# Top-two expert gates: from the input stage into the attention loop, head by head

## The chip, the cores and the metric

The kernel runs on one core of a Trainium2 chip. The metric is device time in microseconds (us), the median of the runs shown, lower being better. Five engines work side by side and wait for each other by semaphores: TensorE (PE; its weight loads are shown as PEld), VectorE (DVE), ScalarE (ACT), GpSimd (POOL) and SyncE (SP), which issues most DMAs.

## The reference, cut to what matters

The model has four layers over 32 sequences of 128 tokens, 256 wide: cross attention, an attention with experts (here), cross attention, and a feed-forward network with experts. The expert attention has 8 heads of 128, and for each head 8 value experts and 8 output experts. Two routers give each token a weight for each expert of each head, and only the best two count:

```
def gate(x, w):                        # w: 64 x 256, 8 experts for each of 8 heads
    probs = sigmoid(einsum('bsd,ed->bse', x, w).reshape(B, S, 8, 8))
    vals, idx = top_k(probs, 2)
    vals = vals / clip(vals.sum(-1), 1e-9) * route_scale
    return (one_hot(idx, 8) * vals[..., None]).sum(-2)
gate_v, gate_o = gate(x, sel_v_w), gate(x, sel_o_w)
v   = einsum('bshep,bshe->bhsp', x @ v_w, gate_v)          # weighted sum of 8 value experts
att = softmax(q @ k.T / sqrt(128));  ctx = att @ v
out = einsum('bshep,hepd->bsd', ctx * gate_o, o_w)         # weighted sum of 8 output experts
x   = x + out                                              # x in is layer-normed ahead of all this
```

All experts are computed here, and the gates, mostly zero, weight their results.

## The kernel before, in words

Everything lies with tokens on the 128 partitions, one block being one sequence. Two functions matter.

`expert_inputs` (lines 481 to 750) prepares the 32 blocks once. For each block VectorE normalises it (L611), TensorE transposes it (L538), ScalarE makes a rounded copy and a full copy (L574, L575), GpSimd takes their difference as the low part (L693), TensorE multiplies the parts by the router weights (the logits, L548), ScalarE takes exp of the negated logits (L581), and VectorE adds one (L616). That is 1 / sigmoid, kept in `gate` (128 numbers a token: 64 for values, 64 for outputs). SyncE stores both parts to HBM (L738) and, behind block 11's store, reads the first two groups back (L744). ScalarE and GpSimd split the first head's weights in two halves of four pieces in between (L598, L713). Two buffers of each kind let two blocks be under way.

For each group of 4 blocks, `link` (L618 to 663) finds the two smallest of 8 in all 8 heads and both routers by a chain of 16 VectorE operations, each waiting for the one before: minimum, mark, break ties by rank, take it out, the same again, reciprocals, sum, weights. They work on 64 rows of 8 (512 numbers a partition) or on the 64 or 128 results. The links of group g - 1 are written between the steps of group g, four to a block; those of the last group come at the end. GpSimd then multiplies the two marks by their weights and adds them into `gate` (L699, L702).

`expert_attention` (lines 759 to 1118) loops over 8 heads and, in each, over 8 groups of 4 blocks; VectorE, ScalarE, GpSimd and SyncE run these as an outer loop over pairs of heads with an inner loop over pairs of groups for each head of the pair (`groups`, L828). TensorE's order is written out in a group (L1080 to 1111): projections q and k (L1034); eight value units of 512 columns (two a block, L1045), with scores (L1054), transposes (L1059) and mixes (L1065) between them; sixteen output units (L1073). Results go to six PSUM buffers for units and two for all else. A unit's buffer is free when VectorE has added up the unit six before (`e_ready`, L1018).

VectorE's group (L960 to 1006) copies the group's gates of this head into `gv` and `go` (L963), then goes over the eight value units: ahead of units 0, 1, 4 and 5 it takes the maximum of a block's scores (L970), then it does four multiply-adds from PSUM (L983, L986). GpSimd adds the two halves of a block's sum (L924) once VectorE has its two units. Behind the units come a reciprocal (L990), the scaled output gates (L993) and 24 updates of X from PSUM (L1004); ScalarE and GpSimd do the last output unit of each block (L910, L933, L939). ScalarE's exponentials (L897) wait for the maxima.

Of the kernel before, what the change touches and what calls it, by code (L numbers as in the profile page):

```python
# [14 lines left out]
P = 128  # L15
# [459 lines left out]
GB = 4  # L475
# [5 lines left out]
def expert_inputs(nc, X, mv, rstd, const, selw, rsc, gate, xs_dram, xg, raw, W0, hw_dram, keep):  # L481
# [9 lines left out]
    R = GB * 2 * SH  # L491
    LINKS = 4 * GB
    with ExitStack() as ctx:
# [3 lines left out]
        def sem(name):  # L497
            return keep.enter_context(nc.semaphore(n + name))
# [6 lines left out]
        left = sb("left", [P, R, SE])  # L505
        mark = [[sb(f"mark{u}{k}", [P, R, SE]) for k in range(2)] for u in range(2)]
        two = sb("two", [P, 2, R])
        one, total = sb("one", [P, R]), sb("total", [P, R])
        weight = [sb(f"weight{u}", [P, 2, R]) for u in range(2)]
        rank = const["rank"][:, None, :].to_broadcast([P, R, SE])  # L510
# [5 lines left out]
        chained = sem("chained")  # L516
        held, raw_in, w0h_done, w0l_done = sem("held"), sem("raw_in"), sem("w0h_done"), sem("w0l_done")
        weighted, taken = sem("weighted"), sem("taken")
# [4 lines left out]
        def wide(x):  # L523
            return x[:, :, None].to_broadcast([P, R, SE])

        def piece(g):
            return slice(g * PIECE, (g + 1) * PIECE)

        def rows(g):

            return gate[:, bass.ds(g * GB, GB), :].rearrange("p b (r e) -> p (b r) e", e=SE)
# [71 lines left out]
        def _(dve):  # L603
            dve.sem_inc(chained, 1)
# [13 lines left out]
            def link(g, u, k):  # L618


                first, second = mark[u][0][:], mark[u][1][:]
                if k == 0:
                    dve.wait_ge(g_done, (g + 1) * GB)
                    dve.wait_ge(weighted, (g + 1) * 3)
                dve.wait_ge(chained, g * LINKS + k + 1)
                if k == 0:
                    dve.sem_inc(held, 1)
                    ins = nc.vector.tensor_reduce(two[:, 0, :], rows(g), AX_X, ALU.min)
                elif k == 1:
                    ins = nc.vector.tensor_tensor(first, rows(g), wide(two[:, 0, :]), ALU.is_equal)  # L630
                elif k == 2:

                    ins = nc.vector.tensor_tensor(first, first, rank, ALU.mult)
                elif k == 3:
                    ins = nc.vector.tensor_reduce(one[:], first, AX_X, ALU.max)
                elif k == 4:
                    ins = nc.vector.tensor_tensor(first, first, wide(one), ALU.is_equal)
                elif k == 5:

                    ins = nc.vector.scalar_tensor_tensor(out=left[:], in0=first, scalar=TAKE_OUT, in1=rows(g), op0=ALU.mult, op1=ALU.add)  # L640
                elif k == 6:
                    ins = nc.vector.tensor_reduce(two[:, 1, :], left[:], AX_X, ALU.min)
                elif k == 7:
                    ins = nc.vector.tensor_tensor(second, left[:], wide(two[:, 1, :]), ALU.is_equal)
                elif k == 8:
                    ins = nc.vector.tensor_tensor(second, second, rank, ALU.mult)
                elif k == 9:
                    ins = nc.vector.tensor_reduce(one[:], second, AX_X, ALU.max)
                elif k == 10:
                    ins = nc.vector.tensor_tensor(second, second, wide(one), ALU.is_equal)  # L650
                elif k == 11:

                    ins = nc.vector.reciprocal(two[:], two[:])
                elif k == 12:
                    ins = nc.vector.tensor_tensor(total[:], two[:, 0, :], two[:, 1, :], ALU.add)
                elif k == 13:
                    ins = nc.vector.tensor_scalar(total[:], total[:], 1e-9, None, ALU.max)
                elif k == 14:
                    ins = nc.vector.reciprocal(one[:], total[:])
                else:  # L660
                    ins = nc.vector.scalar_tensor_tensor(out=weight[u][:], in0=one[:, None, :].to_broadcast([P, 2, R]), scalar=rsc[:, 0:1],
                                                         in1=two[:], op0=ALU.mult, op1=ALU.mult)
                ins.then_inc(chained, 1)

            def group(g, u):

                for j in range(GB):
                    if not isinstance(g, int) or g >= 1:
                        link(g - 1, 1 - u, 4 * j)
                    one_more(g * GB + j, j % 2)  # L670
                    if not isinstance(g, int) or g >= 1:
                        link(g - 1, 1 - u, 4 * j + 1)
                    if not isinstance(g, int) or g < NG - 1:
                        normalise(g * GB + j + 4, j % 2)
                    if not isinstance(g, int) or g >= 1:
                        link(g - 1, 1 - u, 4 * j + 2)
                        link(g - 1, 1 - u, 4 * j + 3)
# [12 lines left out]
        def _(pool):  # L690
# [4 lines left out]
            def weigh(g, u):  # L695

                pool.wait_ge(chained, (g + 1) * LINKS + 1)
                for k in range(2):
                    nc.gpsimd.tensor_tensor(mark[u][k][:], mark[u][k][:], wide(weight[u][:, k, :]), ALU.mult).then_inc(weighted, 1)  # L699
                pool.wait_ge(weighted, (g + 2) * 3 + 2)  # L700
                pool.sem_inc(taken, 1)
                nc.gpsimd.tensor_tensor(rows(g), mark[u][0][:], mark[u][1][:], ALU.add).then_inc(weighted, 1)  # L702
# [12 lines left out]
            pool.sem_inc(weighted, 2 * 3)  # L715
# [9 lines left out]
            weigh(NG - 2, 0)  # L725
            weigh(NG - 1, 1)
            pool.wait_ge(w0l_done, NG)
            pool.wait_ge(weighted, (NG + 2) * 3)
# [24 lines left out]

HW_Q, HW_K, HW_V, HW_O = 0, KC * SP, 2 * KC * SP, 2 * KC * SP + KC * SE * SP
HW = HW_O + SE * D
PIECE = HW // NG


def expert_attention(nc, X, gate, const, xs, raw, W0, hw_dram, xs_dram, keep):

# [20 lines left out]
    with ExitStack() as ctx:  # L781
# [174 lines left out]
        def _(dve):  # L956
# [977 lines left out]
```

## Time and profile before

| | |
|---|---|
| median of 3 runs | 3450.81 us (3449.37 to 3452.25) |
| profiled execution, span | 3452.6 us |
| busy: PE, PEld | 3049.9 us (88%), 2585.8 us (75%) |
| busy: DVE, ACT, POOL | 2267.1 us (66%), 1474.9 us (43%), 1521.4 us (44%) |
| mean granted clock of TensorE | 0.940 |
| input stage, expert attention | from about 430 us, from about 573 us, to about 2316 us |

Of the profiled execution nothing is shown but the span, from its first to its last instruction. A row of the timeline has the start (us from the span's start), the length in us, the engine, the line, the operation, output <- inputs, shape and count, and in brackets how long the engine stood idle before it and what ended that. A row of the table by stretches has the stretch, its length, for PE, PEld, DVE, ACT and POOL the busy us and (the count of instructions), then the granted clock (1.00 is 2.4 GHz, 0.50 is 1.2 GHz), the DMA engines' busy share, and GB/s. A row on one line has the count and ns (least/median/most). A row of DMA issues ends with KB each and the median us from issue to landing. A row of waits has who waited for whom, the sum in us, how often, and the longest. Matmul ends are modelled.

### The profile page before, as it was taken

The numbers are of one execution on the slowest core, as the hardware profiler recorded it, in microseconds if no ns is written. First come the engines' busy times: TensorE is split into PE (matmuls) and PEld (weight loads), VectorE is DVE, ScalarE is ACT, GpSimd is POOL, SyncE is SP. The second block draws the span as 40 slices with busy tenths as digits, with TensorE's granted clock in tenths as the row PEclk, the third lists the DMA queues.
The fourth block names the chain that finished last, engine by engine and source line by source line (L and its number), as shares of the span: only waits on it lengthen the run. The fifth ranks groups of instructions, "written<-read, shape, count | busy, mean of one in ns | idle before, by whom it ended". The sixth has DMA issues, their size and how long they took to land. (4 is left out here: it accounts for less than half of the span.)

```text
span 3452.6 us, 69573 instructions
## 1 busy us (share of the span) xinstructions
PE 3049.9 (88%) x18532; PEld 2585.8 (75%) x18532; DVE 2267.1 (66%) x6386; ACT 1474.9 (43%) x5204; POOL 1521.4 (44%) x1920
## 2 busy tenths in 40 slices
PE   5899755999999999999999999986888877999980
PEld 4777644888888888888888888865777677999980
DVE  4555487777777777777777777775777665554534
ACT  4878631333333333333333333325888613333320
POOL 3544454333444333444333444333444405665657
PEclk9999956999999999999999999998999958999995
DMA  2000031111122211122111122111000013222214
GB/s 81 11 11 12 8 122 51 68 68 68 67 77 81 68 67 67 67 80 78 67 67 67 68 86 72 67 64 41 11 11 11 14 41 95 75 80 74 80 42 144
DMA packets 113897, 209.74 MB, mean 61 GB/s; under 512 B 10690, under 2 KB 41668, under 8 KB 113220
## 3 DMA queue, kind: packets, MB, share of 16 engines
q1 hardware_dynamic: 106244, 188.56, 16.0%
q0 software_dynamic: 6912, 18.88, 2.0%
q8 instruction: 51, 0.84, 0.1%
q14 instruction: 114, 0.93, 0.1%
q10 hardware_dynamic: 576, 0.53, 0.1%
HBM read 142.91 MB, written 27.27 MB: 49 GB/s over the span
## 5 line engine op out<-in xcount | busy, mean ns | idle before, releaser
L1004 DVE SCALAR_TENSOR_TENSOR X<-ea_psE,ea_gn,X 128x256 f32 x1536 | 613.5, 475 | 73.3 <-PE ea_psE L1073 45.8
L986 DVE SCALAR_TENSOR_TENSOR raw<-ea_psE,ea_gv,raw 128x128 f32<-128x128 f32 x1536 | 441.5, 343 | 71.4 <-PE ea_psE L1045 70.2
L319 POOL TENSOR_TENSOR x_pr<-x_pr,x_rr 128x512 f32<-128x512 f32 x256 | 276.4, 1083 | 406.7 <-DVE x_rr L382 403.8
L924 POOL TENSOR_TENSOR raw<-raw 128x128 f32<-128x128 f32 x256 | 118.1, 461 | 669.7 <-DVE raw L986 669.7
L1045 PE MATMUL ea_psE<-ea_W,xs 128*128 128x512 f32 x1536 | 407.7, 405 | 0.0
L1045 PE MATMUL ea_psE<-W,xs 128*128 128x512 f32 x1536 | 407.6, 405 | 0.0
L1073 PE MATMUL ea_psE<-W,ea_cs 128*128 128x512 f32 x1536 | 379.8, 400 | 0.0
L1073 PE MATMUL ea_psE<-ea_W,ea_cs 128*128 128x512 f32 x1536 | 379.8, 400 | 0.0
L910 ACT ACTIVATE raw<-ea_psE,ea_gn 128x256 f32<-128x256 f32 x512 | 201.0, 475 | 332.3 <-PE ea_psE L1073 332.3
L1073 PEld LDWEIGHTS ea_psE<-W,ea_cs 128*128 128x128 f32 x1536 | 281.0, 188 | 64.2
L1073 PEld LDWEIGHTS ea_psE<-ea_W,ea_cs 128*128 128x128 f32 x1536 | 281.0, 188 | 64.2
L1045 PEld LDWEIGHTS ea_psE<-ea_W,xs 128*128 128x128 f32 x1536 | 272.1, 189 | 49.8
L1045 PEld LDWEIGHTS ea_psE<-W,xs 128*128 128x128 f32 x1536 | 272.1, 189 | 49.8
L933 POOL TENSOR_TENSOR raw<-raw 128x256 f32<-128x256 f32 x256 | 189.7, 741 | 171.7 <-ACT raw L910 171.7
L1556 ACT ACTIVATE ff_hw<-ff_psH,ff_b1s 128x256 f32<-128x256 f32 x320 | 134.4, 472 | 279.2 <-PE ff_psH L1511 256.7
L1592 POOL TENSOR_TENSOR ff_hs<-ff_hw,ff_hs 128x512 fp32r<-128x512 f32 x160 | 231.3, 1464 | 44.0 <-DVE ff_hs L1616 43.2
L897 ACT ACTIVATE ea_pr<-ea_psM,ea_nm 128x128 f32<-128x128 f32 x256 | 94.2, 368 | 330.8 <-DVE ea_nm L970 330.8
L1511 PE MATMUL ff_psH<-ff_xs,ff_W 128*128 128x256 f32 x1920 | 228.0, 279 | 3.6 <-issue 3.6
L970 DVE TENSOR_REDUCE ea_nm<-ea_psM 128x1 f32<-128x128 f32 x256 | 74.5, 291 | 238.6 <-PE ea_psM L1054 236.8
L1525 PE MATMUL ff_psY<-ff_W,ff_hs 128*128 128x256 f32 x1920 | 230.1, 280 | 0.0
L1511 PEld LDWEIGHTS ff_psH<-ff_xs,ff_W 128*128 128x128 f32 x1920 | 224.3, 190 | 4.0 <-issue 4.0
L1616 DVE CAST ff_hs<-ff_hw 128x512 fp32r<-128x512 f32 x160 | 148.4, 946 | 116.3 <-ACT ff_hw L1556 116.3
(185 smaller groups left out, 5915.8 us busy)
## 6 DMA issues: line engine op xcount, KB each, us to landing
xs<-xs_dram SPq DMA_DIRECT2D x66, 1024.0 KB, 5.8
ea_stage<-in_hw SPq DMA_DIRECT2D x64, 288.0 KB, 5.5
ea_W<-ea_split SPq DMA_DIRECT2D x64, 288.0 KB, 2.5
W<-ea_split SPq DMA_DIRECT2D x64, 288.0 KB, 2.6
ff_stage<-in_fw SPq DMA_DIRECT2D x32, 512.0 KB, 4.1
y_dram<-ff_yr SPq DMA_DIRECT2D x40, 256.0 KB
x_cT<-in_ctxT SPq DMA_DIRECT2D x64, 128.0 KB, 2.1
xs_dram<-ei_xs SPq DMA_DIRECT2D x32, 256.0 KB, 2.0
```

Source lines behind the costliest of these rows:

```text
L319: nc.gpsimd.tensor_tensor(pr[u][:, q], pr[u][:, q], rr[u][:, q, :, None].to_broadcast([P, HQ, T]), ALU.mult).then_inc(pn_ready, 1)
L910: nc.scalar.activation(sc[b][e], psE[:, out_unit[b, LAST] % NK, e * D:(e + 1) * D], ACT.Copy, scale=gn[:, b, 2 * LAST + e:2 * LAST + e + 1 ...
L933: nc.gpsimd.tensor_tensor(sc[b][0], sc[b][0], sc[b][1], ALU.add).then_inc(paired, 1)
L986: ins = nc.vector.scalar_tensor_tensor(out=acc, in0=src, scalar=w, in1=acc, op0=ALU.mult, op1=ALU.add)
L1004: nc.vector.scalar_tensor_tensor(out=xb, in0=src, scalar=gn[:, b, 2 * j + e:2 * j + e + 1], in1=xb, op0=ALU.mult, op1=ALU.add).then_inc(ad ...
L1045: ins = nc.tensor.matmul(out, xs[u][:, b, px, c, :], W[s][pw][:, col:col + 512], start=(k == 0), stop=(k == len(PARTS) * KC - 1))
L1073: ins = nc.tensor.matmul(out, cs[b][pc][:], W[s][pw][:, col:col + 512], start=(k == 0), stop=(k == len(PARTS) - 1))
L1511: ins = nc.tensor.matmul(psH[:, q, c2, :], W[s][pw][:, c * FF + f * P:c * FF + (f + 1) * P], xs[u][px][:, c, :], start=(k == 0), stop=(k = ...
L1525: ins = nc.tensor.matmul(psY[:, u, t, :], hs[u][ph][:, f, t * P:(t + 1) * P], W[s][pw][:, col:col + D], start=(k == 0), stop=(k == FC * le ...
L1556: ins = nc.scalar.activation(hw[q][:, c2, :], psH[:, q, c2, :], ACT.Gelu_apprx_tanh, bias=b1s[s][:, f:f + 1])
L1592: nc.gpsimd.tensor_tensor(hs[u][1][:, part, :], hw[q][:], hs[u][0][:, part, :].bitcast(F32), ALU.subtract).then_inc(hl_done, 1)
L1616: nc.vector.tensor_copy(hs[u][0][:, q * HP:(q + 1) * HP, :], hw[q][:]).then_inc(hh_done, 1)
```

## The change

The chain and its marks leave `expert_inputs`: no links on VectorE, no weighing on GpSimd, and `gate` keeps 1 + exp. A new class `Gates` computes one head's gates, of both routers and all 32 blocks (again 64 rows of 8), by 20 links on VectorE: a copy that gathers the head's numbers, the 16 as before, and the three that GpSimd did. They go into one of two tiles `G`. The 20 links of head 0 run ahead of the loop. Those of head h + 1 are spread over groups 0 to 6 of head h, one each ahead of value units 2, 4 and 6 (the last head computes head 0's again, which nobody reads). VectorE's eight groups of a head are written out for both heads of a pair, with one loop over the pairs left around them; the copies `gv` and `go` are gone, and the group's operations read `G`. The other engines' programs in `expert_attention` stay.

```
@@ expert_inputs, VectorE
-            group(0, 0)
-            with dve.Fori(0, NG // 2 - 1) as k:
-                group(k * 2 + 1, 1)
-                group(k * 2 + 2, 0)
-            group(NG - 1, 1)
-            for k in range(LINKS):
-                link(NG - 1, 1, k)
+            with dve.Fori(0, NB // 2 - 2) as k:
+                for u in range(2):
+                    one_more(k * 2 + u, u)
+                    normalise(k * 2 + 4 + u, u)
+            for b in range(NB - 4, NB):
+                one_more(b, b % 2)
+            dve.wait_ge(g_done, NB)
@@ expert_inputs, GpSimd
-            def weigh(g, u):
...
-                    if j == 1 and not (isinstance(g, int) and g < 2):
-                        weigh(g - 2, u)
@@ new
+LINKS = 20
+class Gates:
...
+    def link(self, dve, k, h, s, base):
...
+        dve.wait_ge(self.chained, base + k)
+        if k == 0:
+            src = self.gate[:].rearrange("p b (k c) -> p b k c", k=2)[:, :, :, bass.ds(h * SE, SE)]
+            ins = nc.vector.tensor_scalar(vals.rearrange("p (b k) e -> p b k e", k=2), src, 1.0, None, ALU.mult)
+        elif k == 1:
+            ins = nc.vector.tensor_reduce(two[:, 0, :], vals, AX_X, ALU.min)
+        elif k == 2:
+            ins = nc.vector.tensor_tensor(first, vals, wide(two[:, 0, :]), ALU.is_equal)
...
+        elif k == 17:
+            ins = nc.vector.tensor_tensor(first, first, wide(weight[:, 0, :]), ALU.mult)
+        elif k == 18:
+            ins = nc.vector.tensor_tensor(second, second, wide(weight[:, 1, :]), ALU.mult)
+        else:
+            ins = nc.vector.tensor_tensor(self.G[s][:], first, second, ALU.add)
+        ins.then_inc(self.chained, 1)
@@ expert_attention, VectorE
-            def body(n, h, g, s, u):
-
-                for k, dst in ((0, gv), (1, go)):
-                    ins = nc.vector.tensor_scalar(dst[u][:], gate[:, bass.ds(g * GB, GB), bass.ds(k * SH * SE + h * SE, SE)], 1.0, None, ALU.mult)
-                ins.then_inc(gates_in, 1)
-                dve.wait_ge(gates_in, n + 1)
+            def links(h, after, s, unit, g):
+
+                if unit in (2, 4, 6):
+                    k = 3 * g + (unit - 2) // 2
+                    if k < LINKS:
+                        gates.link(dve, k, after, 1 - s, (h + 1) * LINKS)
+
+            def body(n, h, after, g, s):
+                dve.wait_ge(gates.chained, (h + 1) * LINKS)
...
                             scores_max(scores_at[unit])
+                        links(h, after, s, unit, g)
                         dve.wait_ge(e_done, n * NU + unit + 1)
...
-                            w = gv[u][:, b, j * (SE // 2) + e:j * (SE // 2) + e + 1]
+                            w = gates.of(s, g * GB + b, 0)[:, j * (SE // 2) + e:j * (SE // 2) + e + 1]
...
-            groups(dve, body)
+            for k in range(LINKS):
+                gates.link(dve, k, 0, 0, 0)
+            with dve.Fori(0, SH // 2) as hh:
+                for s in range(2):
+                    h = hh * 2 + s
+                    after = dve.snap((h + 1) % SH)
+                    for g in range(NG):
+                        body(h * NG + g, h, after, g, s)
```

## Rows read from the trace of the kernel before

**Rows 1.** Table by stretches, input stage and expert attention; columns as above.
```profile
451.00:500.00 49.00, 23.27 (x98) 19.61 (x97) 47.08 (x73) 13.19 (x41) 27.84 (x26) 0.50 0.30 108
...
552.00:573.30 21.30, 0.00 (x0) 0.00 (x0) 15.47 (x28) 0.00 (x0) 7.41 (x6) 0.50 0.00 0
...
627.00:2316.00 1689.00, 1689.00 (x7947) 1385.17 (x7946) 1253.18 (x3975) 591.31 (x1923) 675.06 (x1055) 1.00 0.21 72
```

**Rows 2.** Timeline, input stage: logits of blocks 2 and 6, GpSimd's split.
```profile
443.04 1.54 PE L548 MATMUL ei_psL<-ei_ws,ei_xs 128*128 128x128 f32 x6 [5.93 <-POOL ei_xs L693]
...
450.55 1.54 PE L548 MATMUL ei_psL<-ei_ws,ei_xs 128*128 128x128 f32 x6 [0.15 <-POOL ei_xs L693]
...
451.86 6.39 POOL L713 TENSOR_TENSOR W<-raw,W 128x576 fp32r<-128x576 f32 x4
...
458.21 0.78 POOL L693 TENSOR_TENSOR ei_xs<-ei_xf,ei_xs 128x256 fp32r<-128x256 f32 x1
```

**Rows 3.** Timeline, input stage: the read-back of two groups, and what waits behind.
```profile
473.40 0.96 SPq L744 DMA_DIRECT2D xs<-xs_dram  x2
...
483.02 0.38 ACT L574 ACTIVATE ei_xs<-ei_psX 128x256 fp32r<-128x256 f32 x1 [6.91 <-DMA xs_dram<-ei_xs]
...
485.03 1.54 PE L548 MATMUL ei_psL<-ei_ws,ei_xs 128*128 128x128 f32 x6 [5.00 <-POOL ei_xs L693]
```

**Rows 4.** Timeline of VectorE: the last group's chain of 16 links, cut.
```profile
557.04 0.69 DVE L628 TENSOR_REDUCE ei_two<-gate 128x64 f32<-128x512 f32 x1 [0.26 <-DVE ei_weight L661]
...
558.52 1.45 DVE L633 TENSOR_TENSOR ei_mark<-ei_mark,consts 128x512 f32<-128x512 f32 x1
...
563.12 0.69 DVE L644 TENSOR_TENSOR ei_mark<-ei_left,ei_two 128x512 f32<-128x512 f32 x1
...
568.08 0.35 DVE L661 SCALAR_TENSOR_TENSOR ei_weight<-ei_one,rsc,ei_two 128x128 f32<-128x128 f32 x1
```

**Rows 5.** Timeline, from the last exponential to the attention's first transpose.
```profile
551.72 0.28 ACT L581 ACTIVATE ei_ex<-ei_psL 128x128 f32<-128x128 f32 x1 [1.00 <-PE ei_psL L548]
...
570.79 1.26 POOL L702 TENSOR_TENSOR gate<-ei_mark 128x512 f32<-128x512 f32 x1 [0.18 <-POOL ei_mark L699]
...
573.48 4.38 PE L1034 MATMUL ea_psM<-xs,W 128*128 128x512 f32 x12 [21.80 <-SPq L852]
...
579.48 0.29 DVE L970 TENSOR_REDUCE ea_nm<-ea_psM 128x1 f32<-128x128 f32 x1 [5.80 <-PE ea_psM L1054]
...
580.07 0.19 ACT L897 ACTIVATION_READ_ACCUMULATOR ea_pr<-ea_psM,ea_nm 128x1 f32 x1
...
582.05 0.14 PEld L1059 LDWEIGHTS ea_psM<-consts,ea_pr 128*128 128x128 f32 x1
```

**Rows 6.** Timeline of one steady group: VectorE's gaps, updates of X, TensorE's long run.
```profile
611.27 1.12 DVE L986 SCALAR_TENSOR_TENSOR raw<-ea_psE,ea_gv,raw 128x128 f32<-128x128 f32 x4 [0.46 <-PE ea_psE L1045]
...
613.12 0.29 DVE L970 TENSOR_REDUCE ea_nm<-ea_psM 128x1 f32<-128x128 f32 x1 [0.72 <-PE ea_psM L1054]
...
614.73 0.29 DVE L970 TENSOR_REDUCE ea_nm<-ea_psM 128x1 f32<-128x128 f32 x1 [0.29 <-PE ea_psM L1054]
...
617.95 1.13 DVE L986 SCALAR_TENSOR_TENSOR raw<-ea_psE,ea_gv,raw 128x128 f32<-128x128 f32 x4 [0.69 <-PE ea_psE L1045]
...
620.09 4.79 DVE L1004 SCALAR_TENSOR_TENSOR X<-ea_psE,ea_gn,X 128x256 f32 x12 [0.43 <-DVE ea_gn L993]
...
620.88 8.23 PEld L1073 LDWEIGHTS ea_psE<-W,ea_cs 128*128 128x128 f32 x36
```

**Rows 7.** Waits of the whole span: VectorE at a group's start.
```profile
DVE ea_gv L963 <- issue: 53.2, 15, 3.9
```

**Rows 8.** One line's instructions (L633, input stage), and two rows of the page.
```profile
L633 DVE TENSOR_TENSOR ei_mark<-ei_mark,consts x8: 678/1207/1634, 450.5 to 558.5; 128x512 f32<-128x512 f32 x8
...
L924 POOL TENSOR_TENSOR raw<-raw 128x128 f32<-128x128 f32 x256 | 118.1, 461 | 669.7 <-DVE raw L986 669.7
...
xs_dram<-ei_xs SPq DMA_DIRECT2D x32, 256.0 KB, 2.0
```

More of the change, by code:

```diff
@@ L478, with expert_inputs @@
 PARTS = ((0, 0), (0, 1), (1, 0))
-def expert_inputs(nc, X, mv, rstd, const, selw, rsc, gate, xs_dram, xg, raw, W0, hw_dram, keep):
+def expert_inputs(nc, X, mv, rstd, const, selw, gate, xs_dram, xg, raw, W0, hw_dram, keep):
     n = "ei_"
     NL = 2 * SH * SE
-    R = GB * 2 * SH
-    LINKS = 4 * GB
     with ExitStack() as ctx:
@@ L504, in expert_inputs @@
         ws = sb("ws", [P, 2, KC, NL], F32R)
[L505 to L510, printed above, removed]
         psX = [ctx.enter_context(nc.psum_tensor(n + f"psX{u}", [P, 512], F32)) for u in range(2)]
@@ L515, in expert_inputs @@
         l_done, e_done, g_done = sem("l_done"), sem("e_done"), sem("g_done")
-        chained = sem("chained")
-        held, raw_in, w0h_done, w0l_done = sem("held"), sem("raw_in"), sem("w0h_done"), sem("w0l_done")
-        weighted, taken = sem("weighted"), sem("taken")
+        raw_in, w0h_done, w0l_done = sem("raw_in"), sem("w0h_done"), sem("w0l_done")
         xs_out = [sem(f"xs_out{u}") for u in range(2)]
@@ L521, in expert_inputs @@
         block = ctx.enter_context(nc.Block())
-        def wide(x):
-            return x[:, :, None].to_broadcast([P, R, SE])
         def piece(g):
             return slice(g * PIECE, (g + 1) * PIECE)
-        def rows(g):
-            return gate[:, bass.ds(g * GB, GB), :].rearrange("p b (r e) -> p (b r) e", e=SE)
         @block.tensor
@@ L616, in one_more @@
                 nc.vector.tensor_scalar(row(gate, b), ex[u][:], 1.0, None, ALU.add).then_inc(g_done, 1)
[L618 to L677, printed above, removed]
@@ L693, in low @@
                 nc.gpsimd.tensor_tensor(xs[u][:, 1], xf[u][:], xs[u][:, 0].bitcast(F32), ALU.subtract).then_inc(xl_done, 1)
-            def weigh(g, u):
[L697 to L702, printed above, removed]
             def group(g, u):
@@ L768, in expert_attention @@
+def expert_attention(nc, X, gate, const, rsc, xs, raw, W0, hw_dram, xs_dram, keep):
     n = "ea_"
@@ L800, in expert_attention @@
         qT, kT = cut(GB * T), cut(GB * T)
-        gv, go = [sb(f"gv{u}", [P, GB, SE]) for u in range(2)], [sb(f"go{u}", [P, GB, SE]) for u in range(2)]
+        gates = Gates(nc, gate, const, rsc, sb, sem("chained"))
         gn = sb("gn", [P, GB, SE])
@@ L819, in expert_attention @@
         added = sem("added")
-        gates_in = sem("gates_in")
         nm_done, rr_done, gn_done = sem("nm_done"), sem("rr_done"), sem("gn_done")
@@ L1866, in build @@
             with Signals(nc) as signals:
-                expert_inputs(nc, X, mv, rstd, const, selw, rsc, gate, xs_dram, xs, raw, W0, io["hw"], signals)
-                expert_attention(nc, X, gate, const, xs, raw, W0, io["hw"], xs_dram, signals)
+                expert_inputs(nc, X, mv, rstd, const, selw, gate, xs_dram, xs, raw, W0, io["hw"], signals)
+                expert_attention(nc, X, gate, const, rsc, xs, raw, W0, io["hw"], xs_dram, signals)
         statistics(nc, "ln2_", X, mv, keep)
```

54 lines of the change are left out of this document (47 added, 7 removed).

## The prediction

> **What bounds the kernel now.** I read the busy table by slices first: the change touches only the stages between 430 and 2316 us, so everything outside is left as it is. Then the table by stretches [rows 1]. In the attention stage (627 to 2316) TensorE is busy for 1689.00 of 1689.00 us at the full granted clock, while VectorE has 1253 us of work: the 64 groups, (2316 - 573.5) / 64 = 27.2 us each, are TensorE's, and VectorE has a quarter of each free. In the input stage it is the other way round: from 451 to 500 VectorE is busy for 47.08 of 49 us and TensorE for about half, at the lower of its two clock levels (0.50, 1.2 GHz); and from 552 to 573.3 TensorE does nothing at all. So the same work, VectorE's top-two chain, sits on the path in one stage and would sit in a gap in the other. The timeline of both stages gives the rest: how fast the input stage goes where the chain doesn't slow it [rows 2, 3], what the chain costs alone [rows 4], what stands between the last logits and TensorE's first projection [rows 5], and how wide VectorE's gaps in a group are [rows 6].
>
> **Input stage: what goes.** 8 x 16 links leave VectorE, 8 x 3 operations leave GpSimd. What is late next is the loop logits, exponential, the two copies, GpSimd's low part, logits of the next block but one. The timeline shows it almost free of the chain (one link of it begun) from block 2 to block 6: logits at 443.04 and 450.55, two pairs of blocks, 3.75 us a pair, and the last thing waited for is GpSimd's low part, not VectorE [rows 2]. I take 3.75 us for every pair and keep the three interruptions, which are not VectorE's:
> - Up to block 8 nothing changes: its low part starts at 458.21, behind the four weight pieces that GpSimd splits from 451.86 for 6.39 us [rows 2]. Its logits start about 459.1; block 12's at 459.1 + 2 x 3.75 = 466.6.
> - The read-back of two groups waits for block 11's store, about 464.5 + 2.0 us of landing [rows 8] = 466.5. Before, ScalarE's next copy ran 483.02 - 473.40 = 9.6 us behind that issue, held by a store queued behind it, and logits followed 2.0 us later [rows 3]. So block 14's logits come at 466.5 + 9.6 + 2.0 = 478.1. This cost was partly under the chain before and is now all visible.
> - Block 22: + 4 x 3.75 = 493.1, block 23's 1.6 later; then GpSimd's other four pieces, 6.4, and a low part, 0.8: block 24's logits at 501.9. Block 30: + 11.25 = 513.1; block 31's end near 516.3, its gate and the last store's landing near 516.9.
> Before, the last exponential began at 551.72, yet the stage ended with GpSimd's last gate operation at 570.79 + 1.26 = 572.05, and TensorE's first matmul came at 573.48, 1.4 later [rows 5]. Now 516.9 + 1.4 = 518.3: **55 us less**. Bounds: at the least the tail alone goes (572.05 - 552.0 = 20 us); at the most the read-back costs nothing extra, 61 us.
>
> **The first chain, now ahead of the attention loop.** 20 links in a row: 16 of them took 568.08 + 0.35 - 557.04 = 11.4 us, of which about 1 us was waiting beside GpSimd (one took 1.45 and not 0.69) [rows 4]; GpSimd is idle here, so 10.4. Three more on 512 elements at 0.73 make 2.2, and the gathering copy lies between 0.2 and 0.7, taken at 0.45, as the nearest row with that many elements is a 512-element operation of 0.69 that reads two inputs [rows 4]. Sum 13 us. TensorE doesn't wait for it; it starts its projections at once, and needs the first maximum from VectorE 579.48 - 573.48 = 6.0 us later. So the maximum is 7.0 us late; the transpose behind it had 582.05 - (580.07 + 0.19) = 1.8 us to spare [rows 5], so TensorE stops for 5.2, and VectorE's backlog of two units adds under 1. I take **6 us**; 5 to 8.5, the upper end if the granted clock falls back to 0.50 in the gap.
>
> **20 links in each head's groups 0 to 6.** Per group three links (two in group 6, none in 7), ahead of value units 2, 4 and 6. Queued behind each on VectorE are the multiply-adds of that unit and, one unit on, the next maximum; ScalarE's exponentials, GpSimd's sums of values and TensorE's transposes wait for those. The gaps in a steady group are 0.46 us ahead of unit 3, 0.72 us ahead of the third maximum, 0.29 ahead of the fourth and 0.69 ahead of the last unit [rows 6].
> - Link 1 (0.73) is absorbed: unit 2 starts late, but those 0.46 and 0.72 swallow it.
> - Link 2 (0.73) finds 0.29, so the fourth maximum is 0.44 late; ScalarE's release reaches TensorE about 0.1 late.
> - Link 3 (0.73) finds 0.69: 0.44 + 0.73 - 0.69 = 0.48 late at the start of the 24 updates of X, otherwise at 620.09. The sixth output unit after the start of TensorE's long run, 620.88 + 6 x 3 x 8.23 / 36 = 625.0, waits for the twelfth update, 620.09 + 4.79 = 624.88 [rows 6]: 0.12 to spare, so TensorE is some 0.35 late. The second batch starts from TensorE and takes up the rest.
> Groups 0 to 3 have three long links: 4 x 8 x 0.35 = 11 us. Group 4 (one long reciprocal, two short ones), 5 and 6 fit or lose 0.1: 1 us. **12 us**. Bounds: 0 if the gaps hold all of it; 13 x 8 = 104 if every link lengthened the path by its whole length. I take the sum over the gaps, since TensorE and VectorE both have these rows.
>
> **Edits at nothing.** The two gate copies at a group's start go (they lay in a 3 us gap, under TensorE's projections). The written-out groups replace VectorE's inner loops, at whose returns VectorE stood 3.5 us, 15 times, waiting for nothing shown [rows 7]: TensorE was busy without a break through all of these [rows 1], so removing them earns nothing, and the three returns of the outer loop left cost nothing by the same cover. If that cover is gone, each costs up to 3.5.
>
> **Sum.** -55 + 6 + 12 = -37. From the profiled span, 3452.6, that is 3415.6; the runs' median is 3450.81, 1.8 under it (nothing beside the span is shown of the profiled execution): **3414 us**.
>
> **A rule weighed.** An operation with two inputs from SBUF took 678 ns alone, 1207 in the median and up to 1634 beside GpSimd [rows 8]. The Trainium skill (SBUF — State Buffer, "Who interferes with whom") says that a VectorE instruction with two SBUF inputs and a GpSimd instruction that reads SBUF exclude each other, whoever issues first keeping the port for the whole instruction. By that rule links 1 and 3 meet GpSimd's sum of values, and the order decides. In my sum VectorE is first, since that sum waits for VectorE's last multiply-add and the link doesn't; the other order is the second rival.
>
> **Rivals.**
> 1. *The input stage gains less.* For: the 3.75 us stand on two pairs only, and GpSimd's splits can still hold VectorE's normalising. Against: in those pairs the wait is GpSimd's. At 4.75 us a pair over the nine pairs stepped by 3.75 above it is 9 us less, 3423; at 5.75, 3432. Still faster.
> 2. *GpSimd gets the port first.* Two links a group then wait 0.46 us for its sum [rows 8] in 32 groups: 2 x 0.46 x 32 = 29 us, 3443. For: the two start within 0.1 us of each other. Against: the link has no wait.
> 3. *VectorE becomes the bound of the value part* (slower). The gaps were what let TensorE run through; if a late maximum delays exponential, transpose, sum and the next maximum in turn, each link adds itself: 104 in place of 12, 3414 + 92 = 3506. It decides from a loss of 49 us, 1.5 us in each of 32 groups. For: 2.2 us of links against 1.7 us of gaps. Against: six PSUM buffers and 0.7 to 1.8 us between results and their use.
> 4. *Straight-line code is fetched late* (slower). VectorE's loop is four times as long; a 3.5 us stand once a group inside the value part, less 1 us of gap, is 2.5 x 64 = 160 us: 3574. Against: all 15 stands are at a loop's return, none inside a body [rows 7].
>
> **Chances.** Forecast (3403 to 3423) 0.58; rival 1 0.19; rival 2 0.09; rival 3 0.08; rival 4 0.04; 0.02 for more than I see. 0.2% is 7 us, about what a measurement of this kernel can tell from no change. Faster by more than that: the forecast, rival 1, half of rival 2, and the rest, 0.83; within it 0.05; slower 0.12. The range holds the forecast, rival 1 and the start of rival 2: 3402 to 3440.
>
> **What would show it.** Right: the first projection near 518, VectorE idle for half of the input stage, TensorE without work for 5 to 8 us in the first group only, periods of 27.5 us in groups 0 to 3 of a head and 27.2 in group 7. Wrong: pairs above 4 us apart, value-part waits of TensorE on VectorE near 1 us, links of 1.1 us, or VectorE standing inside a group with nothing awaited.

## The result, and the profile after

The changed kernel takes 3395.7 us in the median (3391.8 to 3399.3, four runs) against 3451.2 (3449.4 to 3452.3) before: a ratio of 0.984 (95% interval 0.982 to 0.985), 55 us less. The forecast was 37 us less; the time lies 18 us under it and below the forecast range. The direction and both large terms came out; the term of 12 us for the links within the groups did not, and it is most of the miss.

The two profiled spans, 3452.6 and 3390.4, differ by 62.2 us. From the first rows of each stage (a group's period, here and below, is the time from its first projection to the next group's):

| stretch | before | after | difference |
|---|---|---|---|
| ahead of the input stage (its first VectorE operation) | 430.39 | 427.96 | -2.4 |
| input stage, up to the first projection | 143.09 | 84.79 | **-58.3** |
| first group of the attention | 28.70 | 34.01 | **+5.3** |
| the next 62 groups | 1686.81 | 1687.16 | **+0.35** |
| from the last group's start to the end | 1163.61 | 1156.48 | -7.1 |

The first and nearly all of the last stretch are code that the change doesn't touch. In the twelve profiles of this study the last stretch takes 1154.6 to 1163.6 us, and that of before is the longest of them; the kernel before with only VectorE's loop written out has 1158.7. So I count its 7 us as scatter, one profile a kernel, and not as the change's.

**Input stage.** Table by stretches of the changed kernel (columns as ahead of the prediction):

```profile
451.00:500.00 49.00, 32.73 (x146) 28.86 (x144) 19.28 (x38) 18.98 (x61) 22.76 (x26) 0.50 0.39 139
...
537.00:2250.00 1713.00, 1713.00 (x8059) 1404.38 (x8058) 1317.42 (x4060) 600.13 (x1951) 710.32 (x1070) 1.00 0.21 72
```

VectorE is busy for 19 of 49 us where it was for 47 [rows 1], and TensorE gets through 146 matmuls there, not 98. In the attention VectorE has more work than before and TensorE still has none of the time free. Timeline of the changed kernel's input stage, several engines in order of time, cut:

```profile
444.01 1.54 PE L531 MATMUL ei_psL<-ei_ws,ei_xs 128*128 128x128 f32 x6
...
447.77 1.54 PE L531 MATMUL ei_psL<-ei_ws,ei_xs 128*128 128x128 f32 x6
...
449.08 5.53 POOL L623 TENSOR_TENSOR W<-raw,W 128x576 fp32r<-128x576 f32 x4
...
455.42 1.53 PE L531 MATMUL ei_psL<-ei_ws,ei_xs 128*128 128x128 f32 x6 [4.05 <-POOL ei_xs L614]
...
462.78 0.95 SPq L650 DMA_DIRECT2D xs<-xs_dram  x2
...
472.23 0.38 ACT L557 ACTIVATE ei_xs<-ei_psX 128x256 fp32r<-128x256 f32 x1 [7.37 <-DMA xs_dram<-ei_xs]
...
473.82 1.53 PE L531 MATMUL ei_psL<-ei_ws,ei_xs 128*128 128x128 f32 x6 [7.29 <-POOL ei_xs L614]
...
496.48 1.54 PE L531 MATMUL ei_psL<-ei_ws,ei_xs 128*128 128x128 f32 x6 [4.06 <-POOL ei_xs L614]
...
510.70 0.28 ACT L564 ACTIVATE ei_ex<-ei_psL 128x128 f32<-128x128 f32 x1 [1.14 <-PE ei_psL L531]
...
512.75 5.06 PE L1026 MATMUL ea_psM<-xs,W 128*128 128x512 f32 x12 [2.09 <-SPq L832]
```

A pair of blocks takes 447.77 - 444.01 = 3.76 us, and this holds for every pair that nothing interrupts. The three interruptions kept in the forecast are there: the first lump of weight pieces, the read-back (9.5 us from its issue to ScalarE's next copy, taken at 9.6), and the second lump. The lumps are shorter than before, 5.53 us against 6.39 [rows 2]. The first projection follows the last exponential by 2.05 us; before it was 21.8 [rows 5].

**First group.** Timeline of the changed kernel, VectorE and the weight loads, cut:

```profile
511.86 0.43 DVE L697 TENSOR_SCALAR ea_vals<-gate 128x512 f32<-128x512 f32 x1 [0.62 <-PEq L491]
...
513.04 0.69 DVE L701 TENSOR_TENSOR ea_first<-ea_vals,ea_two 128x512 f32<-128x512 f32 x1
513.76 0.69 DVE L703 TENSOR_TENSOR ea_first<-ea_first,consts 128x512 f32<-128x512 f32 x1
...
525.02 0.29 DVE L953 TENSOR_REDUCE ea_nm<-ea_psM 128x1 f32<-128x128 f32 x1
...
525.91 0.14 PEld L1051 LDWEIGHTS ea_psM<-consts,ea_pr 128*128 128x128 f32 x1 [3.92 <-ACT ea_pr L877]
...
528.37 0.30 PEld L1057 LDWEIGHTS ea_psM<-ea_pT,raw 128*128 128x128 f32 x2 [0.99 <-POOL raw L904]
```

The chain takes 13.0 us (the estimate was 13), links that depend on each other start 0.72 us apart, and TensorE stands 3.92 + 0.99 = 4.9 us.

**Groups with links.** Timeline of VectorE in a steady group with three full links (the group's first projection and the second block's mix are TensorE's):

```profile
954.94 2.88 PE L1026 MATMUL ea_psM<-xs,W 128*128 128x512 f32 x12
...
966.08 0.68 DVE L699 TENSOR_REDUCE ea_two<-ea_vals 128x64 f32<-128x512 f32 x1
966.68 0.60 DVE L967 TENSOR_SCALAR raw<-ea_psE,ea_G 128x128 f32<-128x128 f32 x2
...
967.71 0.28 DVE L953 TENSOR_REDUCE ea_nm<-ea_psM 128x1 f32<-128x128 f32 x1
...
968.29 0.19 ACT L877 ACTIVATION_READ_ACCUMULATOR ea_pr<-ea_psM,ea_nm 128x1 f32 x1
...
968.68 0.30 PEld L1057 LDWEIGHTS ea_psM<-ea_pT,raw 128*128 128x128 f32 x2
...
968.94 0.68 DVE L701 TENSOR_TENSOR ea_first<-ea_vals,ea_two 128x512 f32<-128x512 f32 x1
969.54 0.60 DVE L967 TENSOR_SCALAR raw<-ea_psE,ea_G 128x128 f32<-128x128 f32 x2
970.06 1.76 DVE L970 SCALAR_TENSOR_TENSOR raw<-ea_psE,ea_G,raw 128x128 f32<-128x128 f32 x6
...
972.73 4.79 DVE L989 SCALAR_TENSOR_TENSOR X<-ea_psE,ea_gn,X 128x256 f32<-128x256 f32 x12 [0.31 <-DVE ea_gn L978]
```

And the same in group 7 of head 0, which has no link:

```profile
710.00 2.88 PE L1026 MATMUL ea_psM<-xs,W 128*128 128x512 f32 x12
...
721.66 0.60 DVE L970 SCALAR_TENSOR_TENSOR raw<-ea_psE,ea_G,raw 128x128 f32<-128x128 f32 x2
722.55 0.29 DVE L953 TENSOR_REDUCE ea_nm<-ea_psM 128x1 f32<-128x128 f32 x1 [0.29 <-PE ea_psM L1046]
722.76 1.11 DVE L970 SCALAR_TENSOR_TENSOR raw<-ea_psE,ea_G,raw 128x128 f32<-128x128 f32 x4
723.94 0.61 DVE L967 TENSOR_SCALAR raw<-ea_psE,ea_G 128x128 f32<-128x128 f32 x2
724.47 0.60 DVE L970 SCALAR_TENSOR_TENSOR raw<-ea_psE,ea_G,raw 128x128 f32<-128x128 f32 x2
725.76 1.12 DVE L970 SCALAR_TENSOR_TENSOR raw<-ea_psE,ea_G,raw 128x128 f32<-128x128 f32 x4 [0.69 <-PE ea_psE L1037]
...
727.78 4.79 DVE L989 SCALAR_TENSOR_TENSOR X<-ea_psE,ea_gn,X 128x256 f32<-128x256 f32 x12 [0.31 <-DVE ea_gn L978]
```

Count from each group's first projection. The fourth maximum starts at 12.77 with links and 12.55 without: 0.22 us late, not 0.44. The updates of X start at 17.79 and 17.78: not late at all. A link is 0.68 us long, but the next operation on VectorE starts 0.60 behind the link's start (966.08 to 966.68, 968.94 to 969.54). The forecast had taken 0.73, the step of a chain in which each link waits for the one before.

The room, too, is wider than the printed idle time. A multiply-add is 0.34 us long, but the next one starts 0.26 behind its start. Counted from start to start, VectorE is free in the group without links for 722.55 - (721.66 + 2 x 0.26) = 0.37 us ahead of the fourth maximum, where 0.29 is printed; for 0.15 ahead of unit 6 (723.94), where nothing is; and for 0.78 ahead of unit 7 (725.76), where 0.69 is.

Every group's period is 27.20 to 27.21, links or not; only the first group of every second head (numbers 8, 24, 40 and 56 of the 64, which lie inside the body of the loop that is left, not at its return) is 0.08 longer, and together these make the 0.35 us of the table. There X's first update starts 0.66 us behind the gates and not 0.31; no row tells the cause.

### The profile page after: what moved, and what is told of

It reads as the page before. It is cut to its first block and busy times, and to the rows that moved or that the text cites. A ratio compares the mean times of both kernels' runs of the same rounds, so it can differ in the third digit from the quotient of the medians.

```text
span 3390.4 us, 68996 instructions
## 1 busy us (share of the span) xinstructions
PE 3041.6 (90%) x18532; PEld 2580.2 (76%) x18532; DVE 2239.2 (66%) x6310; ACT 1474.3 (43%) x5204; POOL 1511.5 (45%) x1896
## 3 DMA queue, kind: packets, MB, share of 16 engines
q0 software_dynamic: 6912, 18.88, 2.0%
## 5 line engine op out<-in xcount | busy, mean ns | idle before, releaser
L989 DVE SCALAR_TENSOR_TENSOR X<-ea_psE,ea_gn,X 128x256 f32<-128x256 f32 x1536 | 613.7, 475 | 65.6 <-PE ea_psE L1065 47.1
L970 DVE SCALAR_TENSOR_TENSOR raw<-ea_psE,ea_G,raw 128x128 f32<-128x128 f32 x1536 | 439.7, 342 | 28.6 <-PE ea_psE L1037 25.6
L904 POOL TENSOR_TENSOR raw<-raw 128x128 f32<-128x128 f32 x256 | 146.3, 571 | 667.3 <-DVE raw L970 667.3
```

The source lines that it names most:

```text
L904: nc.gpsimd.tensor_tensor(vv[b], va[b][0], va[b][1], ALU.add).then_inc(v_done, 1)
L970: ins = nc.vector.scalar_tensor_tensor(out=acc, in0=src, scalar=w, in1=acc, op0=ALU.mult, op1=ALU.add)
L989: nc.vector.scalar_tensor_tensor(out=xb, in0=src, scalar=gn[:, b, 2 * j + e:2 * j + e + 1], in1=xb, op0=ALU.mult, op1=ALU.add).then_inc(ad ...
```

## The experiments

**The written-out code alone.** Kernel before, with this in place of `groups(dve, body)`:

```
+            with dve.Fori(0, SH // 2) as hh:
+                for s in range(2):
+                    for g in range(NG):
+                        body(hh * (2 * NG) + s * NG + g, hh * 2 + s, g, s, g % 2)
```

> The kernel before, with VectorE's eight groups of a head written out and nothing else changed (its copies of the gates stay at the head of each group). Theory (a link fits into the waits that VectorE has, and the written-out code by itself gives nothing): the groups' period stays at 27.2 us and the time at the 3451 of before, within 1 us; only X's first update starts about 0.1 us nearer to its wait's end. Rival (the links did cost about the 12 us that I predicted, and the written-out code gave as much back): the period falls by about 0.2 us and the time is about 12 us under before, 3439.

Measured: 3453.1 against 3452.7, ratio 1.000 (0.999 to 1.001). Periods 27.20 to 27.24, but 27.3 in the third group of every second head: its 62 groups take 1687.17 us, as much as the changed kernel's (1687.16), with no link in them. X's first update starts 0.31 us behind the gates, not 0.43 [rows 6]. Written-out code earns nothing, and no gain of it hides a cost of the links.

**The input stage alone.** Kernel before, with `expert_inputs` of the changed kernel.

> The kernel before with the changed input stage alone: the gate stage writes 1 + exp(-logit) and nothing more, and the expert attention of before takes these numbers as they stand for its gates; the choice of the two best gates is left out everywhere. Theory: the stage is 58 us shorter, as in the two traces, all of it from the links of the gate chains and their weighing on GpSimd that left it, and the attention takes what it took before (first group 28.7, then 27.2 us): 3451 - 58 = 3393 if the code behind it runs as before, 3384 if the 9.6 us that the changed kernel is also shorter behind the expert attention come with the shorter stage. Rival (part of the 58 us comes from the attention's edits, which start its first loads or its code earlier): the stage is less than 50 us shorter and the time above 3400.

Measured: 3391.5 (ratio 0.983, 0.981 to 0.985). The stage takes 85.40 us from its first VectorE operation to the first projection, 57.7 less than before, so the gain is the stage's own. The first group is 29.4 (28.7 and 29.7 in the two kernels with the input stage of before). This kernel's time doesn't decide between 3393 and 3384 for the rest: its stretch from the last group on, 1154.6, is the shortest seen, and the first stretch is as before (430.9). Three groups of every second head (its third, fifth and seventh) take 27.23 to 27.55 us, 1.9 us more in all; what holds them stays open.

**No links in the groups.** Changed kernel; all heads read the gates of head 0:

```
-                if unit in (2, 4, 6):
+                if False and unit in (2, 4, 6):
...
-                dve.wait_ge(gates.chained, (h + 1) * LINKS)
+                dve.wait_ge(gates.chained, LINKS)
```

> The changed kernel without the 20 links in the groups of each head: the gates of head 0 are worked out ahead of the loop as before and serve all eight heads; the choice for heads 1 to 7 is left out. Theory (160 links in the groups cost nothing, for a link takes 0.60 us of VectorE's queue where 0.94 us are free): 3396 as the changed kernel, within 1 us, period 27.2. Rival of the prediction (0.35 us in each of 32 groups): 12 us less, 3384, period 26.8 to 27.0 in the groups that had a link at unit 6.

Measured: 3396.8 (ratio 0.984, 0.983 to 0.986), period 27.20 to 27.21 throughout; the 62 groups take 1686.81 us against 1687.16 with links. Even these 0.35 us aren't the links': the written-out kernel above has them without a link, and the last kernel below takes 1686.82 with all its links. GpSimd's sum of values, 0.46 us long here, is 0.57 in the mean with the links beside it (page of the changed kernel); no wait of TensorE for it shows there:

```profile
L904 POOL TENSOR_TENSOR raw<-raw 128x128 f32<-128x128 f32 x256 | 146.3, 571 | 667.3 <-DVE raw L970 667.3
```

The changed kernel's links of 512 elements (L699 to L736) stay at 0.68 us, so VectorE is the one that is served first, as the forecast took it and against its second rival.

**No chain ahead of the loop.** Changed kernel:

```
-            for k in range(LINKS):
-                gates.link(dve, k, 0, 0, 0)
+            nc.vector.tensor_scalar(gates.G[0][:].rearrange("p (b k) e -> p b k e", k=2), src, 1.0, None, ALU.mult).then_inc(gates.chained, 1)
+            dve.sem_inc(gates.chained, LINKS - 1)
```

> The changed kernel with the 20 links ahead of the attention's loop replaced by one copy of head 0's 1 + exp(-logit) into the place of its gates, 0.43 us; the choice for head 0 is left out. Theory (the chain ahead of the loop holds the first group's score maxima, and with them TensorE, by 5.3 us): 5 us under the changed kernel, 3391, the first group 28.7 us as in the kernel before. Rival (the first group is late because it begins at half clock with empty buffers, in the kernel before too, and the chain lies beside that): no more than 1 us less, first group 33 to 34 us.

Measured: 3393.2 (ratio 0.983, 0.981 to 0.985), 2.5 under the changed kernel, which the scatter of runs could hide. The traces say it better: the first group is 29.7 us, not 34.0, and TensorE doesn't stand in it. From the stage's first VectorE operation to the second group's start it is 114.9 us (114.8 in the kernel with the stage alone) against 118.8 and 119.9 in the two kernels with the chain: it costs 4 to 5 us. The rival falls.

**How much room is there?** Two more operations of a link's size (products of the gates into a spare tile), at unit 2, then at unit 6:

```
+                        if unit == 2:      # the other kernel: 6
+                            dve.wait_ge(spared, n * 2 + 2)
+                            for k in range(2):
+                                src = gate[:, 4 * k:4 * k + 4, :].rearrange("p b c -> p (b c)")
+                                nc.vector.tensor_tensor(spare[k][:], src, src, ALU.mult).then_inc(spared, 1)
```

> The changed kernel, and in every group two more operations of a link's size on VectorE (the product of 512 gates with themselves into a spare tile) right behind the place of the link at unit 2. Theory (a link costs VectorE's queue 0.60 us, and the group's period grows only by what all waits up to X's first update can't hold): the two take 1.2 us; behind the link at unit 2 the waits at unit 3 and at the third maximum still hold 0.17 + 0.72 = 0.89, so some 0.3 us go on to unit 7, where next to nothing is left: X starts 0.3 later, and TensorE's run on the outputs has 0.2 to 0.3 us in hand: 0 to 10 us over the changed kernel, point 3400. Rival (the period is TensorE's alone and VectorE's waits hold far more than their lengths): no change here nor at unit 6.

Measured: 3413.3 (ratio 0.989, 0.987 to 0.991), 17.6 over the changed kernel; periods 27.66 to 27.69 in groups 1, 2, 3 and 6, 27.4 in the first group of a head, 27.2 to 27.3 in the others. Too much for the theory, for two reasons: the two operations take more than 1.2 us, and I had followed the delay to X's updates alone. Timeline of a group that starts at 796.25, VectorE, GpSimd, ScalarE and TensorE:

```profile
803.76 0.84 POOL L905 TENSOR_TENSOR raw<-raw 128x128 f32<-128x128 f32 x1 [3.56 <-DVE raw L977]
...
804.20 1.55 DVE L967 TENSOR_TENSOR ea_spare<-gate 128x512 f32<-128x512 f32 x2
...
805.68 0.60 DVE L974 TENSOR_SCALAR raw<-ea_psE,ea_G 128x128 f32<-128x128 f32 x2
...
809.57 0.28 DVE L955 TENSOR_REDUCE ea_nm<-ea_psM 128x1 f32<-128x128 f32 x1
...
810.15 0.19 ACT L878 ACTIVATION_READ_ACCUMULATOR ea_pr<-ea_psM,ea_nm 128x1 f32 x1
...
810.46 0.30 PEld L1064 LDWEIGHTS ea_psM<-ea_pT,raw 128*128 128x128 f32 x2 [0.56 <-issue]
810.47 0.48 PE L1064 MATMUL ea_psM<-ea_pT,raw 128*128 128x128 f32 x2 [0.21 <-ACT ea_pr L878]
```

The two take 805.68 - 804.20 = 1.48 us of VectorE's queue: the first, which runs beside GpSimd's sum of values, is 0.95 us long and not 0.68 (0.87 from its start to the second's). The fourth maximum is at 13.32 after the group's start, its exponential ends at 14.09, and TensorE's mix of block 1 begins 0.12 behind that, at 14.21, where it begins at 13.74 in the changed kernel; the matmul's row names that exponential (ACT ea_pr) as what it waited for. The mix writes the PSUM bank that this exponential has to read first (code of the kernel: the miscellaneous results alternate between two banks). In the changed kernel the exponential ends at 968.29 + 0.19 - 954.94 = 13.54, so the mix could begin at 13.66: 0.08 us in hand.

> The same two operations behind the place of the link at unit 6. Theory: there the wait at unit 7 is 0.69 us without a link and the link's 0.60 fill it, so the 1.2 us go through to X's first update in the 48 groups with a link at unit 6 (0.9 to 1.0 us more for TensorE's outputs), and about 0.5 us in the other 16 (0.2 to 0.3 for TensorE): 25 to 50 us over the changed kernel, point 40, so 3436, and groups 0 to 5 of a head near 28.0 us. Rival: no change, 3396, period 27.2.

Measured: 3443.4 (ratio 0.997, 0.996 to 0.998), 47.7 over the changed kernel; periods 27.99 to 28.04 in groups 1 to 3 of a head, 27.3 to 27.6 in group 4, whose link at unit 6 is short, and 27.4 to 27.5 in groups 6 and 7. Group 5, with 28.3 to 28.7, and the first group of every second head, with 28.6 (28.0 in the others), are longer than expected: there each of the two added operations runs beside an operation of GpSimd, is 0.95 us long and takes 0.87 of the queue. In groups 1 to 3 all three of VectorE's operations keep their 0.68, and GpSimd's sum is the one that waits, 2.04 us long. What decides which of the two waits stays open. The last wait of TensorE here is for X. Rows of the first projection and of X in one group, and of TensorE's waits in the attention stage (sum in us, times, longest):

```profile
805.08 2.92 PE L1033 MATMUL ea_psM<-xs,ea_W 128*128 128x512 f32 x12
...
823.96 4.79 DVE L996 SCALAR_TENSOR_TENSOR X<-ea_psE,ea_gn,X 128x256 f32<-128x256 f32 x12 [0.31 <-DVE ea_gn L985]
```

```profile
PEld ea_psE L1072 <- DVE X L996: 54.9, 161, 0.9
PEld ea_psM L1064 <- POOL raw L905: 14.6, 39, 0.8
```

X starts at 18.88, 1.09 us later than in the changed kernel: 2 x 0.60 less 0.11. TensorE's period grows by 0.8, so it has some 0.3 us in hand behind X. (Its waits for GpSimd's sum, 14.6 us in all, lie ahead of that and are part of the 0.8.) In the group of the changed kernel above, unit 7's operations could have started 0.52 behind 970.06 (two of unit 6's stand before them), at 15.64, and were due at 725.76 - 710.00 = 15.76: 0.12 us in hand.

**One operation at unit 4, whole and half.** The theory now has two ends, the mix with 0.08 us in hand and X with 0.12, and a price of 0.60; these two kernels put it to numbers. One operation of 512, then of 256 elements, behind the link at unit 4.

> The changed kernel with one more operation of a link's size (512 products into a spare tile) behind the place of the link at unit 4 in every group. Theory (two waits can end last: TensorE's mix of block 1, which stands behind the fourth maximum and its exponential, has 0.08 us in hand in a group with links, and X's first update 0.12; an operation takes 0.60 us of VectorE's queue): in the groups with links of full size, 0 to 3 and 6, the fourth maximum is 0.60 later and TensorE 0.52, the period 27.72; in group 7, where it takes a link's place, 27.2; groups 4 and 5, whose link at unit 4 is short, 27.3 to 27.5: some 24 us over the changed kernel, 3420. Rival (X's first update alone ends last, with 0.2 to 0.3 us more in hand at TensorE): period 27.4 to 27.5 in the full groups, 8 to 12 us, 3406.

Measured: 3422.6 (ratio 0.991, 0.988 to 0.994), 26.9 over the changed kernel; periods 27.70 to 27.77 in groups 0 to 3 and 6 (but the very first), 27.2 to 27.3 in group 7. That is the theory's 27.72; the rival's 27.4 to 27.5 was not seen in these groups, and TensorE's weight loads wait for X for 1.0 us in the whole stage, as in the changed kernel.

```profile
814.31 0.28 DVE L955 TENSOR_REDUCE ea_nm<-ea_psM 128x1 f32<-128x128 f32 x1
...
815.20 0.30 PEld L1063 LDWEIGHTS ea_psM<-ea_pT,raw 128*128 128x128 f32 x2 [0.62 <-issue]
815.21 0.48 PE L1063 MATMUL ea_psM<-ea_pT,raw 128*128 128x128 f32 x2 [0.27 <-ACT ea_pr L878]
```

In this timeline of the whole operation's kernel the mix waits once more behind the fourth maximum, 0.89 us behind its start as above. The weight load's row names only "issue" (no wait that the profile shows); the matmul's row names ScalarE's exponential.

> The same operation with half the elements (256). Theory: it takes 0.34 us of VectorE's queue (a 256-element link was 0.26 us shorter than a 512-element one, and that one takes 0.60), so TensorE is 0.34 - 0.08 = 0.26 later, the period 27.46 in groups 0 to 3 and 6: some 11 us over the changed kernel, 3407. Rival (X's first update alone): period 27.2 to 27.25, no change in the time.

Measured: 3409.9 (ratio 0.988, 0.985 to 0.990), 14.1 over the changed kernel; periods 27.44 to 27.48 in groups 1 to 3 and 6, where 27.46 was forecast. In these two kernels all that goes beyond the 0.08 us in hand, 0.26 and 0.52 us, comes out as the longer period of every such group.

**All links at the head's start.** Changed kernel, with the 20 links behind the first maximum of group 0 and none elsewhere:

```
-                if unit in (2, 4, 6):
...
+                if unit == 0 and g == 0:
+                    for k in range(LINKS):
+                        gates.link(dve, k, after, 1 - s, (h + 1) * LINKS)
```

> The changed kernel with the 20 links of the next head together ahead of unit 0 of a head's first group, none in the other places. Theory (the links are free only because they are spread, one to a wait): VectorE is free 3.6 us ahead of the first maximum there, and the chain takes 13.0 as ahead of the loop, so the maximum is 9.4 us late and TensorE's first transpose some 8: the first group of each head near 35.5 us, 8 x 8.3 = 66 us over the changed kernel, 3462. Rival (VectorE catches up within the group, since TensorE has six buffers to run ahead in): under 3 us a head, 3396 to 3420.

Measured: 3515.1 (ratio 1.018, 1.016 to 1.020), slower than before; the first group of a head 41.3 to 41.65 us (48.9 in the first head, which has the chain ahead of the loop as well), all others 27.2. The direction is right, the size wrong: 14.2 us a head and not 8.3. Timeline of the third head's start, VectorE and TensorE:

```profile
993.05 0.29 DVE L952 TENSOR_REDUCE ea_nm<-ea_psM 128x1 f32<-128x128 f32 x1 [3.62 <-PE ea_psM L1045]
993.26 0.42 DVE L697 TENSOR_SCALAR ea_vals<-gate 128x512 f32 x1
...
1006.19 0.60 DVE L966 TENSOR_SCALAR raw<-ea_psE,ea_G 128x128 f32<-128x128 f32 x2
...
1008.15 0.45 PE L1050 MATMUL ea_psM<-consts,ea_pr 128*128 128x128 f32 x1 [10.63 <-ACT ea_pr L877]
...
1009.58 2.91 PE L1036 MATMUL ea_psE<-W,xs 128*128 128x512 f32 x6
```

The links went behind the first maximum, so VectorE's 3.62 us of waiting stayed in front of them; I had reckoned as if they filled it. TensorE stands 10.63 us, and behind the stand its six matmuls take 2.91 us and not 1.64. 160 links that are free when spread, one to a wait, cost 119 us in lumps.

**A version that beats both.** Three edits to the input stage of the changed kernel: a weight piece behind each of eight pairs of blocks, the read-back as eight loads of one block, and the chain of head 0's first 16 blocks moved up into the stage:

```
-            for begin, end, half in ((0, 2 * GB // 2 - 2, 0), (2 * GB // 2 - 2, 6 * GB // 2 - 2, 1), (6 * GB // 2 - 2, NB // 2 - 2, None)):
...
+            for g in range(NG):
+                pair(GB - 2 + g)
+                nc.scalar.activation(W0[0][:, piece(g)], raw[:, piece(g)], ACT.Copy).then_inc(w0h_done, 1)
...
+            for g in range(2 * GB):
+                store(GB + 1 + g, GB + 2 + g)
+                sp.dma_start(xg[g // GB][:, g % GB].bitcast(F32), xs_dram[g:g + 1].rearrange("b p l c t -> p (b l) c t")).then_inc(xg_in[g // GB], 16)
...
+                for j in range(4 * (k - NB // 4), min(LINKS, 4 * (k - NB // 4) + 4)):
+                    gates.link(dve, j, 0, 0, 0, 0, NB // 2)
```

> Three edits to the changed kernel's input stage. One: the eight pieces of head 0's weights that ScalarE and GpSimd split in two lumps of four go one behind each pair of blocks from block 9 on; in the trace of the changed kernel a lump holds the logits back by 3.9 us, a piece takes GpSimd 1.38 us and its wait behind a pair's second block is 1.54: 8 us less. Two: the read-back of the first two groups goes as eight loads of 256 KB, one behind each pair's stores, in place of two loads of 1 MB ahead of which ScalarE waited 7.4 us: 7 us less. Three: the chain of head 0 runs for its first 16 blocks inside the input stage, four links a pair of blocks, and only for the other 16 ahead of the attention's loop (half the rows, some 7 us, ahead of the first maximum): 4 us less. Theory: 19 us under the changed kernel, 3377. Rival (the stores and the loads share the queue, and each load makes the pair's next store late by its own 1 us or more, or GpSimd's pieces run into the next pair's low halves): half of that, 3385 to 3390.

Measured: 3381.4 us (3378.9 to 3383.5), ratio 0.979 (0.978 to 0.981) to the kernel before, 14 us under the changed kernel and so between theory and rival. By the trace the stage is 71.3 us (13.5 less) and the first group 29.7 (4.3 less), 17.8 together; 15 and 4 were expected. In this one profile the stretches ahead of the stage and behind the attention, which no edit touches, are 6.5 us longer than in that of the changed kernel; the medians differ by 14. Table by stretches:

```profile
451.00:500.00 49.00, 46.13 (x203) 40.54 (x204) 32.40 (x70) 28.52 (x85) 29.96 (x34) 0.50 0.50 177
```

TensorE, at its lower clock level, is now busy for 46 of 49 us there: what is left of the input stage is nearly all its own.

## Why the prediction was wrong

**Input stage, -55: right, a little short (-58.3).** Pairs of 3.75 us, the two lumps and the read-back came as read. Most of what made it short is the lumps' length: 5.53 us, where 6.39 had been taken from a trace in which VectorE's chain ran beside them. Counted from the stage's first VectorE operation, block 8's logits come 1.3 us ahead of the forecast, block 14's 1.9 and block 24's 3.0 (496.48 above): the two lumps with what follows them give 2.4 of the 3.1.

**First chain, +6: right in mechanism, a little large in size.** 13.0 us long as estimated; the stand is 4.9 and not 5.2 + under 1, and the chain costs 4 to 5.3 by the traces, at or under the low end of its 5 to 8.5.

**Links in the groups, +12: this step failed.** The sum over the gaps, and the two places where a delay would show (the fourth maximum, X's updates), were the right ones, as the added operations show: at unit 4 TensorE waits behind the fourth maximum, at unit 6 on X. Its terms were mis-sized, in three places.
- The price of a link: 0.73, its spacing in a dependent chain; between independent neighbours it takes 0.60. Two links count in the forecast's sum (the first was rightly taken as absorbed), so this is 0.26 us.
- The room: the idle figures of rows 6, 0.29 and 0.69, were taken as all there is. From start to start the room is 0.37 ahead of the fourth maximum and 0.15 + 0.78 = 0.93 from there to unit 7. So the maximum is 0.60 - 0.37 = 0.23 late by this sum (0.22 measured) and not 0.44, and the next link ends with 0.93 - 0.23 - 0.60 = 0.10 us to spare (0.12 by the rows above), where the forecast had X 0.48 late. This is the larger part, 0.32 us.
- TensorE's reserve behind X: 0.12 in the forecast, some 0.3 by the kernel with two operations more at unit 6.

The price alone would have left 0.48 - 0.26 - 0.12 = 0.10 us in each of 32 groups, 3 us. With the room right nothing is left of the 0.35 us a group: the links cost at most 0.35 us in all 62 groups, and the kernels without links or with the last version's input stage say none. But it is only just none: 0.08 us are in hand ahead of the mix, 0.12 ahead of X's updates. The 12 us of this term, 3 of the input stage and 1 of the first chain make 16 of the 18 us that the forecast was off; the rest doesn't show in the stages that the change touches.

**Edits at nothing: right**, by the written-out kernel (ratio 1.000); nothing shows at the loop's remaining returns.

**The rivals.** Rival 1 (pairs above 4 us) did not occur. Rival 2 (GpSimd first) did not in the changed kernel, but with operations added at units 2 and 6 a part of it shows: some of them, beside GpSimd's, took 0.87 us of the queue and not 0.60. Rival 3 has its mechanism: with one operation more at unit 4 each group of full links does lengthen with VectorE. It begins 0.08 us above what the change adds. Rival 4, a stand of 3.5 us in every group, did not occur: one place of the loop's body shows 0.35 us, once in 16 groups.

**The range.** Its low end, 3402, had the links at nothing but no more of the stage's gain, though 61 was the bound given there; with both, -61 + 6 + 0, it would have begun at 3396, where the median is.

## What to carry to other kernels

Price an operation that is to be put into another engine's queue by the step from its start to its neighbour's start where the two are independent, not by its duration and not by its spacing in a dependent chain; here 0.60, 0.68 and 0.72 us. Read the room in that queue from starts as well, as printed idle time leaves out what neighbours overlap (0.08 to 0.09 us at each place here). Then give each delay its own path to the bounding engine, and find on each how late it may be: adding one operation of known length at a place measures that room to a few hundredths. Work that is free one piece to a wait can cost its whole length and more when it stands in one lump: here 13.0 us of links cost 14.2 us a head.

## What the runs showed that was not expected

An operation added behind VectorE's waits delays TensorE by what is left of it beyond the room, to within 0.02 us: periods of 27.20, 27.46 and 27.73 us for nothing, 256 and 512 elements more at one place. And a stand of 10.6 us costs TensorE more than itself: in the kernel with all links at the head's start its granted clock is 1.00 (2.4 GHz) from 990 to 997 us, ahead of the stand, 0.50 (1.2 GHz) from 1008 to 1012.5 and 1.00 again from 1015, and six of its matmuls take 2.91 us just behind the stand, against 1.64 before it.
